# A decoder on one core: the first attention's weights multiplied on VectorE, and each stage's loads issued within the normalisation before it

## What was changed

ScalarE's copy and GpSimd's multiply of the weights go; VectorE multiplies the scores in PSUM by the decays into the same buffer. TensorE waits for the product where it waited for the copy. The places in AT move by up to a row. Every later stage becomes a generator, which allocates what its loads fill and yields the function that issues them; the normalisation ahead of it issues them on the SyncE queue, behind its own loads where it has any.

```diff
-            def scores(n, d):                                  # ScalarE
-                act.wait_ge(s["o_smm"], ONE + 4 * n + d + 1)
-                act.wait_ge(s["intra_mm"], ONE + 4 * n + max(d - 1, 0))
-                act.copy(pm[:, d % 2, :], bk[5 - d % 2][:]).then_inc(s["s_moved"], 1)
...
-            def weights(n, c, d):                              # GpSimd
-                u, q = ring(c)
-                pool.wait_ge(s["s_moved"], ONE + 4 * n + d + 1)
-                op(pm[:, d % 2, :], pm[:, d % 2, :], dec[:, u, q, d, :, :].rearrange("p j t -> p (j t)"), ALU.mult, "pm_done")
...
+            def weights(n, u, q, pair):                        # VectorE
+                dve.wait_ge(s["o_smm"], ONE + 4 * n + 2 * pair + 2)
+                dve.wait_ge(s["intra_mm"], ONE + 4 * n + 2 * pair)
+                for d in (2 * pair, 2 * pair + 1):
+                    dve.tensor_tensor(pm[:, d % 2, :], bk[5 - d % 2][:], dec[:, u, q, d, :, :].rearrange("p j t -> p (j t)"), ALU.mult) \
+                        .then_inc(s["pm_done"], 1)
...
-                    for q, (at_keys, at_gate, at_sums, at_next) in enumerate(AT):
+                    for q, (at_keys, at_near, at_far, at_gate, at_sums, at_next) in enumerate(AT):
+                        if k == at_near and n is not None:
+                            weights(n + q, 1 - u, q, 0)
                         if k == at_keys and p is not None:
                             key_products(p + q, 1 - u, q)
+                        if k == at_far and n is not None:
+                            weights(n + q, 1 - u, q, 1)
...
-            AT = ((2, 6, 7, 7), (10, 12, 13, 14))
+            AT = ((3, 2, 4, 6, 7, 7), (10, 10, 11, 13, 14, 14))
...
             for q in range(SEG):
+                weights(30 + q, 1, q, 0)
+                weights(30 + q, 1, q, 1)
                 gated(30 + q, 1, q)
...
-                pe.wait_ge(s["s_moved"], ONE + 4 * n)
+                pe.wait_ge(s["pm_done"], ONE + 4 * n)
...
+            if next_loads is not None:                         # layer_norm, SyncE
+                next_loads(sp)
...
-        @block.sync                                            # each later stage, here the mixture
-        def _(sp):
-            sp.dma_start(ctx_sb[:], ctx).then_inc(ctx_here, 16)
-            sp.dma_start(ctxT_sb[:], ctxT).then_inc(ctx_here, 16)
...
+    def loads(sp):
+        sp.dma_start(ctx_sb[:], ctx).then_inc(ctx_here, 16)
+        sp.dma_start(ctxT_sb[:], ctxT).then_inc(ctx_here, 16)
+
+    yield loads
...
+        loads = opened(mixture)
+        layer_norm(nc, "ln0a", xf, mean_w, eps, x_in=x_out, next_loads=loads)
...
+        run(mixture)
```

More of the change, by code:

```diff
@@ L67, in close, with load_stream @@
         self.memory.close()
-def load_stream(nc, xf, x_in):
+def load_stream(nc, xf, x_in, next_loads):
     st = Stage(nc, "load")
@@ L79, in _ @@
                 sp.dma_start(xf[:, :, b * S:(b + 1) * S], x_in[:, :, b * S:(b + 1) * S]).then_inc(x_here, 16)
+            for loads in next_loads:
+                loads(sp)
             sp.wait_ge(x_here, 16 * B)
@@ L93, in store_stream, with layer_norm @@
     st.close()
-def layer_norm(nc, name, xf, mean_w, eps_ln, x_out=None, x_in=None):
+def layer_norm(nc, name, xf, mean_w, eps_ln, x_out=None, x_in=None, next_loads=None):
     LAG = 2
@@ L202, in _ @@
                     sp.dma_start(xf[:, :, cols[t]], x_in[:, :, cols[t]]).then_inc(x_here[t], 16)
+            if next_loads is not None:
+                next_loads(sp)
+            if x_in is not None:
                 for t in range(NT):
@@ L221, in context_mixture @@
     g = st.sb("g", [M, 2, W])
+    ctx_here, h_done, gelu_done, g_done = (st.sem(n) for n in ("ctx_here", "h_done", "gelu_done", "g_done"))
+    o_done, add_done = st.sem("o_done"), st.sem("add_done")
+    def loads(sp):
+        sp.dma_start(ctx_sb[:], ctx).then_inc(ctx_here, 16)
+        sp.dma_start(ctxT_sb[:], ctxT).then_inc(ctx_here, 16)
+    yield loads
     ps_h = [st.ps(f"h{k}") for k in range(2)]
     ps_o = [[st.ps(f"o{k}{c}") for c in range(C)] for k in range(2)]
-    ctx_here, h_done, gelu_done, g_done = (st.sem(n) for n in ("ctx_here", "h_done", "gelu_done", "g_done"))
-    o_done, add_done = st.sem("o_done"), st.sem("add_done")
     cols = [slice(t * W, (t + 1) * W) for t in range(NT)]
     with nc.Block() as block:
-        @block.sync
-        def _(sp):
-            sp.dma_start(ctx_sb[:], ctx).then_inc(ctx_here, 16)
-            sp.dma_start(ctxT_sb[:], ctxT).then_inc(ctx_here, 16)
         @block.tensor
@@ L296, in ternary_ffn @@
     hb = st.sb("hidden_b", [P, CI, W])
-    ps = [st.ps(f"bank{k}") for k in range(8)]
     w_here = [st.sem(f"w_here{k}") for k in range(5)]
@@ L310, in schedule, with loads @@
         tile(NT - 1, 1, False)
+    def loads(sp):
+        sp.dma_start(w1[:], w1T).then_inc(w_here[0], 16)
+        sp.dma_start(w2[:], w2T).then_inc(w_here[0], 16)
+        sp.dma_start(sc[:], scales).then_inc(w_here[1], 16)
+        sp.dma_start(h1[:], h1T).then_inc(w_here[2], 16)
+        sp.dma_start(h2[:], h2T).then_inc(w_here[3], 16)
+        sp.dma_start(w3[:], w3T).then_inc(w_here[4], 16)
     st.start_counters()
+    yield loads
+    ps = [st.ps(f"bank{k}") for k in range(8)]
     with nc.Block() as block:
[L314 to L321, removed]
         @block.tensor
@@ L435, in slot_attention, with half_tile, schedule, unit @@
     vecs = st.sb("vectors", [P, 2 * C + 12])
+    here = st.sem("inputs_here")
+    names = ("bias_ready csq_done cms_done croot_done cinv_done pn_half pn_done kv_done kv_copied keys_done keys_copied "
+             "vals_done vals_copied ones_set key_ready val_ready carrier slots_square ms_done ms_ln srs_done scores_done scaled top_done "
+             "minus_done prob_done zinv_done attn_done mass_done mass_ln minv_done attn_normed hid_done reset_done update_done "
+             "cell_done pre_done arg_done new_done dif_done dif2_done slots_done x_added").split()
+    s = {n: st.sem(n) for n in names}
+    HALVES = TW * C
+    LATE = ONE + 1
+    def half_tile(b, k):
+        t, m = k // C, k % C
+        return m, bass.ds(b * S + t * W, W)
+    def schedule(eng, attention, cell):
+        def unit(n, r, b, a, ra, ba):
+            if a is not None:
+                attention(0, a, ra, ba)
+            for k in range(HALVES):
+                cell(n, r, b, k)
+                if a is not None:
+                    attention(k + 1, a, ra, ba)
+        for part in range(HALVES + 1):
+            attention(part, 0, 0, 0)
+        for r in range(ROUNDS):
+            eng.sem_inc(s["carrier"], 1)
+            with eng.Fori(0, B - 1) as b:
+                unit(r * B + b, r, b, r * B + b + 1, r, b + 1)
+            if r < ROUNDS - 1:
+                unit(r * B + B - 1, r, B - 1, (r + 1) * B, r + 1, 0)
+            else:
+                unit(r * B + B - 1, r, B - 1, None, None, None)
+    def loads(sp):
+        for dst, src in ((ctxT, "ctxT"), (wkT, "slot_wkT"), (wq, "slot_wq"), (wvT, "slot_wvT"), (wihT, "slot_wihT"),
+                         (whhT, "slot_whhT"), (vecs, "slot_vectors")):
+            sp.dma_start(dst[:], io[src]).then_inc(here, 16)
+    st.start_counters()
+    yield loads
     bias = st.sb("bias", [P, 8])
@@ L458, in slot_attention @@
     bank = [st.ps(f"bank{k}") for k in range(8)]
-    here = st.sem("inputs_here")
-    names = ("bias_ready csq_done cms_done croot_done cinv_done pn_half pn_done kv_done kv_copied keys_done keys_copied "
-             "vals_done vals_copied ones_set key_ready val_ready carrier slots_square ms_done ms_ln srs_done scores_done scaled top_done "
-             "minus_done prob_done zinv_done attn_done mass_done mass_ln minv_done attn_normed hid_done reset_done update_done "
-             "cell_done pre_done arg_done new_done dif_done dif2_done slots_done x_added").split()
-    s = {n: st.sem(n) for n in names}
-    HALVES = TW * C
-    LATE = ONE + 1
-    current = [xf] + slots
-    def half_tile(b, k):
-        t, m = k // C, k % C
-        return m, bass.ds(b * S + t * W, W)
-    def schedule(eng, attention, cell):
-        def unit(n, r, b, a, ra, ba):
-            if a is not None:
-                attention(0, a, ra, ba)
-            for k in range(HALVES):
-                cell(n, r, b, k)
-                if a is not None:
-                    attention(k + 1, a, ra, ba)
-        for part in range(HALVES + 1):
-            attention(part, 0, 0, 0)
[L485 to L493, removed]
-    with nc.Block() as block:
[L495 to L499, removed]
+    current = [xf] + slots
+    with nc.Block() as block:
         @block.tensor
@@ L782, in quantised_ffn @@
     hm = st.sb("h_scales", [P, X, 4])
[L783 to L788, removed]
     names = ("here ident_here consts wsum_done wtot_done wm_done wscale_done wr_done wc_done wq_done x_copied x_turned xmax xstep xscaled xr_done xq_done xq_turned "
@@ L811, in steps, with loads @@
             step(k, k % X)
+    def loads(sp):
```

(77 more changed lines are left out.)

## The computation

```python
x = _layernorm(x + mesa_attention(x))     # gated linear attention, 16 heads of 16:
                                          #   per token: state H_t = f_t*H + k v^T and A_t = f_t*A + k k^T
                                          #   q* = solve(A_t + lambda, q); o_t = H_t^T q*
x = _layernorm(x + context_mixture(x, ctx))
x = _layernorm(x + quantised_ffn(x))      # weights to -1, 0, 1; rows to 8 bits
x = _layernorm(x + sparse_attention(x))   # compressed, selected and window branches
x = _layernorm(x + slot_attention(x, ctx))# three rounds with a GRU cell
x = _layernorm(x + ternary_ffn(x))
```

## Where the time went without the edit

| | |
|---|---|
| time, median of three | 5141.13 us |
| profiled execution, its own time | 5138.61 us |
| its span | 5136.5 us, granted TensorE clock 0.837 |
| VectorE busy | 2923.6 us, 57% of the span |
| GpSimd busy | 735.0 us, 14% |
| ScalarE's copies of the scores and GpSimd's multiplies | 128 of each; GpSimd's 244.9 us |
| context mixture, TensorE's wait for its loads | 8.2 us |
| last feed-forward, second matrix, issue to landing | 6.9 us |

### Profiler output for the unedited kernel

The page is one execution under the profiler, slowest core; times in us unless marked ns, Lnnn a source line. Parts: engine busy times, 40 slices in busy tenths (PEclk is TensorE's granted clock), DMA queues, the critical chain, the costliest instruction groups (busy, mean ns, idle before and its releaser), DMA issues. The chain is left out here.

```text
span 5136.5 us, 57288 instructions
## 1 busy us (share of the span) xinstructions
PE 4086.6 (80%) x16590; PEld 2408.7 (47%) x16606; DVE 2923.6 (57%) x6381; ACT 1995.4 (39%) x4207; POOL 735.0 (14%) x783
## 2 busy tenths in 40 slices
PE   5566656665665556779898989799988999999999
PEld 3344444443544433437575757333333444444443
DVE  4999999999999936947574747333342000000001
ACT  5444444444444225835353535455542111111112
POOL 1222322322322211011010100011110000000000
PEclk7666666666666568979897989899999999999999
DMA  0000000000000010010000000000002000000000
GB/s 19 6 8 9 7 8 9 7 8 9 7 7 7 7 43 26 0 33 1 1 1 1 1 1 0 21 0 0 0 0 90 0 0 0 0 0 0 0 0 33
DMA packets 41576, 47.69 MB, mean 9 GB/s; under 512 B 5791, under 2 KB 34001, under 8 KB 40352
## 3 DMA queue, kind: packets, MB, share of 16 engines
q1 hardware_dynamic: 39264, 44.31, 2.5%
q0 software_dynamic: 1024, 0.28, 0.2%
q10 hardware_dynamic: 1088, 0.84, 0.1%
HBM read 36.47 MB, written 8.39 MB: 9 GB/s over the span
## 5 line engine op out<-in xcount | busy, mean ns | idle before, releaser
L411 DVE SCALAR_TENSOR_TENSOR all_x<-ffn_bank,ffn_row_scales,all_x 128x512 f32 (+1 forms) x16 | 12.0, 750 | 972.7 <-PE ffn_bank L367 972.7
L346 PE MATMUL ffn_bank<-ffn_hidden_a,ffn_h 128*128 128x512 f32 x1024 | 440.8, 592 | 0.0
L358 PE MATMUL ffn_bank<-ffn_hidden_b,ffn_h 128*128 128x512 f32 x1024 | 440.8, 592 | 0.0
L2452 DVE TENSOR_TENSOR mesa_far_products<-mesa_far_products 128x128 f32<-128x128 f32 (+22 forms) x656 | 423.0, 645 | 3.5
L2444 DVE TENSOR_TENSOR mesa_far_products<-mesa_U 128x1760 f32<-128x1760 f32 (+3 forms) x224 | 403.6, 1802 | 0.0
L346 PEld LDWEIGHTS ffn_bank<-ffn_hidden_a,ffn_h 128*128 128x128 f32 x1024 | 194.6, 190 | 244.9 <-issue 243.0
L358 PEld LDWEIGHTS ffn_bank<-ffn_hidden_b,ffn_h 128*128 128x128 f32 x1024 | 194.6, 190 | 244.9 <-issue 244.9
L1583 DVE TENSOR_REDUCE nsa_top<-nsa_scores 128x4 f32<-128x256 f32 (+2 forms) x384 | 181.7, 528 | 210.4 <-PE nsa_scores L1302 210.4
L1882 PE MATMUL mesa_bank<-mesa_identity,mesa_k_beta 128*128 128x128 f32 x64 | 21.2, 435 | 327.7 <-ACT mesa_solution L2032 327.7
L1941 PE MATMUL mesa_bank<-mesa_identity,mesa_o_normed 128*128 128x128 f32 x64 | 22.0, 447 | 311.2 <-POOL mesa_o_normed L2271 311.2
L2271 POOL TENSOR_TENSOR mesa_weights<-mesa_weights,all_x 128x512 f32<-128x512 f32 x128 | 244.9, 1931 | 110.4 <-ACT mesa_weights L2082 110.1
(11 more groups left out here) (455 smaller groups left out, 8932.2 us busy)
## 6 DMA issues: line engine op xcount, KB each, us to landing
mesa_x_chunk<-in_x SPq DMA_DIRECT2D x32, 128.0 KB, 2.5
mesa_x_residual<-in_x SPq DMA_DIRECT2D x32, 128.0 KB, 2.5
x_out<-mesa_wo_out SPq DMA_DIRECT2D x32, 128.0 KB, 2.2
all_x<-x_out SPq DMA_DIRECT2D x8, 512.0 KB, 7.9
ffn_h<-in_h1T SPq DMA_DIRECT2D x1, 4096.0 KB, 15.8
ffn_h<-in_h2T SPq DMA_DIRECT2D x1, 4096.0 KB, 24.9
x_out<-all_x SPq DMA_DIRECT2D x8, 512.0 KB, 3.1
nsa_mask_float<-in_nsa_mask SPq DMA_DIRECT2D x8, 136.0 KB, 2.1
```

The source lines that it names most:

```text
L346: mm = pe.matmul(ps[4 + m % 2][:], h1[:, c, m * P:(m + 1) * P], ha[:, c, :], start=c == 0, stop=c == CI - 1)
L358: mm = pe.matmul(ps[4 + m % 2][:], h2[:, c, m * P:(m + 1) * P], hb[:, c, :], start=c == 0, stop=c == CI - 1)
L2452: a = step(dve.tensor_tensor(far_p[:, 0:half * size, :], far_p[:, 0:half * size, :], far_p[:, (left - half) * size:left * size, :], ALU.add))
```

## Measured

New time over old: 0.9824, so faster.

The kernel takes 5046.43 us (median of four runs, 5045.22 to 5047.47) against 5139.24 us before: a ratio of 0.9824, 95% interval 0.981 to 0.9839, or 93 us less. The prediction was 5062 us, between 5015 and 5105.

A forecast was written before the change was run, and what follows sets the result against it. The prediction took VectorE to bound the first attention and waits for weights to cost the later stages. From 5141 us it took 30, 5 and 40 off to 5066, then said 5062, 8 in 10 between 5015 and 5105.

The forecast's parts named there:

- VectorE sets the pace in the first attention: First attention: VectorE idles almost nowhere, ScalarE and GpSimd have slack, so its gains or losses reach the end almost one to one.
- GpSimd's multiplies cost VectorE 3.2 to 3.8 us a chunk: First attention: removing 128 GpSimd multiplies returns VectorE 1.6 to 1.9 us per pair, 102 to 122 us over 32 chunks.
- The forecast's low end: First attention: 1.6 us lost per pair of GpSimd multiplies, 3.2 per chunk, 102 us over 32 chunks.
- VectorE pays 83 to 88 us for the multiplies: First attention: four added 128x512 multiplies per chunk at 0.69 us cost at most 88 us, perhaps 83 with overlap.
- 30 + 5: First attention: net gain of 30 us in the solves (range 15 to 40), plus about 5 in the last two chunks.
- The last 4 us of the forecast: Whole kernel: 5066 lowered to 5062 us in case more GpSimd collisions go.
- The last two chunks, which nothing hides, give 5 us: End of the first attention: losing a ScalarE copy and a slow GpSimd step saves about 5 us together.
- The scores are there when VectorE comes to them: First attention: the multiplies stand late enough in the elimination that the scores should already be there; no size given.
- The loads give 40 us: Later stages: earlier weight loads take 40 us off, since a barrier and the first instructions stay.
- The split: Later stages: the loads' 40 us shared over five stages, written as 9 + 10 + 11 + 4 + 6.
- The ternary feed-forward's term: Last feed-forward: 6 us off from earlier loads, its second matrix landing 6.9 us after issue.
- The way to slower: First attention: collisions stay, 88 us are paid and loads give only 40, making 5189 us; chance of slower 0.04.

## Looking back

### Why the prediction was right, and what it mis-sized

The main cause on the first attention's side is that GpSimd's 128 multiplies, for which VectorE never waited, held up VectorE, which sets the pace there. With the same number of GpSimd multiplies put back beside the changed kernel, on data that nobody uses, it took 5159.74 us instead of 5046.43, 113 us more. With memsets in their place it took 5046.33. The other half of the 93 us are the early loads: they alone, with the first attention as before, gave 5096.62 us against 5136.82.

- *VectorE sets the pace in the first attention, so that what it gains or loses goes to the end.* Right. Its busy tenths are 4 in the first slice of the span and 9 in the thirteen behind it, before and after. In the eliminations it waited for other engines for 0.7 us in all before and 1.2 us after. The time from one group of two chunks to the next fell from 111.0 to 107.6 us, 48 us over 14 groups. The end gave 2.3 us more, and the start lost 3.1, as the second group began at 178.3 us instead of 175.2 (between 175.6 and 177.3 in the other runs); together that is the first attention's 47 us.
- *GpSimd's multiplies cost VectorE 3.2 to 3.8 us a chunk.* The mechanism was right, and the size lies at the top of that range or a little above it. The lengthening beside them came to 121.0 us, 3.8 a chunk; the multiplies put back cost 0.96 us each, 3.9 a chunk. Reckoned from the period it is 4.1: a pair of added multiplies starts 1.20 us ahead of the next instruction, so four cost 2.4 us a chunk, and the chunk became 1.7 us shorter all the same. The forecast's low end set a scalar_tensor_tensor of 192 elements against the 0.62 us of an operation of 448; without GpSimd beside it, it takes about 0.40.
- *VectorE pays 83 to 88 us for the multiplies.* Too high: they take 0.68 us each, but the second of a pair begins 0.60 us after the first, so 128 of them are 77 us. Both misses lie on the same side, and the first attention gave 47 us where 30 + 5 were forecast. The last 4 us of the forecast, from 5066 to 5062, were taken off without a row.
- *The last two chunks, which nothing hides, give 5 us.* From the store of the third last chunk to that of the last it was 67.7 us and is 63.9: 3.8. With ScalarE's copy kept and the multiply on VectorE it is 67.6, so it was the copy that counted there, and the slow GpSimd step next to nothing.
- *The scores are there when VectorE comes to them.* Right: in the eliminations it waited 1.2 us for them. They are early enough that even the detour by ScalarE's copy left the group at 107.6 us.
- *The loads give 40 us, less than the waits that they end, since a barrier and the first instructions stay.* 40 measured by themselves, 46 between the two traces. The split was 4, 9, 11, 10 and 6 us for the five stages, and the traces have 1.9, 10.4, 13.8, 10.1 and 9.9. The first is small because the start of the next normalisation took 2.2 us more: 0.7 us of set-up moved ahead of it, and 1.5 us were lost as TensorE's granted clock stood at 0.50 there. The third varies by 11 us between traces of the same code. The ternary feed-forward's term was too small: it was taken from a transfer that lands in 6.9 us, but the stage's first matmul now follows 3.0 us after the start of the normalisation's last instruction, where it followed 11.6 us after it.
- *The way to slower was that the collisions stay because GpSimd's other work meets VectorE elsewhere.* It does meet it, but as often as before: its other instructions lengthened VectorE's by 93 us before and 95 after.

How two engines come to hold each other up can be told by which instructions suffer. In the first attention before the change, 80 reciprocals ran beside a GpSimd instruction and 176 did not, and both took 0.342 us; scalar_tensor_tensor, with two inputs in SBUF, took 0.96 us beside one (86 of them), where the shortest of the same widths average 0.44. The Trainium skill, page "SBUF — State Buffer", section "Who interferes with whom", has it that a VectorE instruction with two SBUF inputs contends with a GpSimd instruction that reads SBUF and not with one that only writes it, and that the second to come is blocked until the first is done. By that rule a multiply would cost VectorE at most about its own undisturbed length and the memsets nothing; this case's traces agree, with 0.96 us lost for each multiply of 1.26 to 1.30, and 6.9 us of lengthening in all under 384 memsets. They agree on the blocking too: one GpSimd multiply stood 3.73 us while VectorE's products of 1920 elements and sums of 960 ran, and then an add of 384 elements on VectorE took 1.39 us for 0.50.

### What to carry to other kernels

An elementwise instruction given to GpSimd "because it is idle" is paid by VectorE where VectorE is the limit and works on two SBUF operands: here 0.96 us for a 128x512 multiply that costs VectorE 0.60 when it does it itself. Look for VectorE instructions of one shape with two durations, and at what GpSimd does beside the long ones, before counting GpSimd's work as free; what GpSimd only writes may stay there, as the memsets did here at no cost. And weights of the next stage can be issued in the stretch before it wherever their buffers fit beside what that stretch needs: at five such boundaries this gave 40 us.

### What was not expected of the hardware

A multiply from PSUM and SBUF and one from two SBUF operands, both 128x512 in float32, took the same: 683 and 687 ns. 384 memsets on GpSimd, 209 us of its time, left hardly a mark on VectorE's instructions (6.9 us of lengthening in all, and a period of 107.5 us against 107.6).
